# A recurrence that interleaves a projection: one of three projection tiles of a step moves behind the products

### What is the reference?

```python
def cell(h, x):
    gi = x @ W_ih + b_ih              # does not depend on h
    gh = h @ W_hh + b_hh
    i_r, i_z, i_n = jnp.split(gi, 3, axis=-1)
    h_r, h_z, h_n = jnp.split(gh, 3, axis=-1)
    r = jax.nn.sigmoid(i_r + h_r)
    z = jax.nn.sigmoid(i_z + h_z)
    n = jnp.tanh(i_n + r * h_n)
    h_new = (1.0 - z) * n + z * h
    return (h_new, h_new)
...
for e in range(N_EXPERTS):
    out = out + combine[:, e, None] * (x @ Wa[e] @ Wb[e])
```

### What was edited?

In the steps 1 to 61 of a block, one projection tile moves from ahead of the second half of the products to the end of the step. A usual step had two tiles ahead and one behind and now has one ahead and two behind; the seven steps with a fourth tile had three and one and now have two and two. Step 0 (none and two) and steps 62 and 63 (none) stay. The order of the tiles and their number in each step stay as well.

```diff
 def tile_schedule(steps, tiles):
 
     extra = {5, 13, 21, 29, 37, 45, 53}
-    counts = [(0, 2)] + [(3, 1) if t in extra else (2, 1) for t in range(1, steps - 2)] + [(0, 0)] * 2
+    counts = [(0, 2)] + [(2, 2) if t in extra else (1, 2) for t in range(1, steps - 2)] + [(0, 0)] * 2
     assert sum(a + b for a, b in counts) == tiles
```

### What did one profiled run look like?

How to read it: one execution, slowest core, us unless ns; L and a number is a source line. 1 busy time by engine, 2 the same in 40 slices (tenths; PEclk the granted TensorE clock), 3 DMA queues, 4 the chain that set the end, 5 groups by cost and what they waited for, 6 DMA issues and landing times. The chain is left out here.

```text
span 10527.1 us, 516114 instructions
## 1 busy us (share of the span) xinstructions
PE 10330.0 (98%) x224296; PEld 5969.7 (57%) x224320; DVE 5471.8 (52%) x29233; ACT 1279.3 (12%) x4704; POOL 44.3 (0%) x63
## 2 busy tenths in 40 slices
PE   7999999999999999999999999999999999988999
PEld 4555555555555555555555555555555555554444
DVE  4555555555555555555555555555555555553111
ACT  2111111111111111111111111111111111001110
POOL 0000000000000000000000000000000000000000
PEclk9999999999999999999999999999999999999999
DMA  6111111111111111111111111111111111002111
GB/s 143 38 39 41 36 42 37 40 39 40 40 39 39 37 42 38 41 39 39 39 40 39 37 41 37 40 41 39 39 40 37 38 42 37 16 10 82 48 51 45
DMA packets 997464, 443.60 MB, mean 42 GB/s; under 512 B 507680, under 2 KB 978720, under 8 KB 994080
## 3 DMA queue, kind: packets, MB, share of 16 engines
q1 hardware_dynamic: 992352, 397.12, 14.9%
q0 software_dynamic: 2752, 12.61, 0.4%
HBM read 325.66 MB, written 83.89 MB: 39 GB/s over the span
## 5 line engine op out<-in xcount | busy, mean ns | idle before, releaser
L437 PE MATMUL gh_ps<-w_hh_parts,h_parts 128*12 128x288 bf16 (+1 forms) x196608 | 8368.4, 327 | 121.2 <-DVE h_parts L362 61.0
L437 PEld LDWEIGHTS gh_ps<-w_hh_parts,h_parts 128*12 128x12 bf16 x196608 | 4804.5, 88 | 3392.5 <-DVE h_parts L362 380.8
L311 DVE STREAM_TRANSPOSE gh<-gh_ps 128x288 f32<-128x288 f32 (+1 forms) x2048 | 1192.5, 582 | 2530.5 <-PE gh_ps L437 2530.5
L456 PE MATMUL gi_ps<-x_t,w_ih_tile 128*32 128x256 f32 x24576 | 1658.3, 381 | 49.6 <-DMA w_ih_tile<-in_L_cond_W_ih 49.6
L408 ACT ACTIVATE gate<-pre 128x24 f32<-128x24 f32 (+1 forms) x2048 | 470.4, 230 | 7205.4 <-DVE pre L324 7205.4
L456 PEld LDWEIGHTS gi_ps<-x_t,w_ih_tile 128*32 128x32 f32 x24576 | 741.5, 111 | 637.9 <-DMA w_ih_tile<-in_L_cond_W_ih 56.3
L317 DVE TENSOR_REDUCE gh_sum<-gh 128x36 f32<-128x108 f32 (+1 forms) x2048 | 651.9, 318 | 71.0
L332 DVE TENSOR_TENSOR r_cand<-h_cand,gate 128x12 f32<-128x12 f32 (+1 forms) x2048 | 360.3, 176 | 610.5 <-ACT gate L408 610.5
L344 DVE TENSOR_TENSOR zn<-one_minus_z,cand 128x12 f32<-128x12 f32 (+1 forms) x2048 | 360.3, 176 | 428.7 <-ACT cand L411 427.8
L411 ACT ACTIVATE cand<-cand_in 128x12 f32<-128x12 f32 (+1 forms) x2048 | 441.7, 216 | 1112.9 <-DVE cand_in L335 1112.9
L759 PE MATMUL ps_u<-ht,wa 128*128 128x512 f32 x1024 | 449.4, 593 | 0.4
(11 more groups left out here) (75 smaller groups left out, 1189.7 us busy)
## 6 DMA issues: line engine op xcount, KB each, us to landing
w_ih_tile<-in_L_cond_W_ih SPq DMA_DIRECT2D x1548, 128.0 KB, 2.7
gi_scratch<-gi_stage SPq DMA_DIRECT2D x384, 128.0 KB, 1.9
gi<-gi_scratch SPq DMA_DIRECT2D x128, 384.0 KB, 4.6
x_raw<-in_x SPq DMA_DIRECT2D x272, 64.0 KB, 2.0
h_scratch<-h SPq DMA_DIRECT2D x512, 32.0 KB, 1.5
h_raw<-h_scratch SPq DMA_DIRECT2D x8, 2048.0 KB, 7.3
x_nat<-in_x SPq DMA_DIRECT2D x8, 2048.0 KB, 11.7
out<-y_out SPq DMA_DIRECT2D x64, 256.0 KB, 2.0
```

Source lines behind the costliest of these rows:

```text
L311: nc.vector.transpose(gh[k][:, :, :, :], ps[k][sp_][:, 0:GATES * n * Q].rearrange("p (q c i) -> p q c i", q=GATES, i=Q))\
L437: ins = nc.tensor.matmul(ps[k_out][t % 2][j * Q:j * Q + SPLIT * B, 0:GATES * (o1 - o0) * Q], h_parts[:, (t - 1) % 2, c, :, :].rearrange("p ...
L456: ins = nc.tensor.matmul(ps_i[m % 2][j * Q:(j + 1) * Q, 0:COLS], w_i[m % WR][:, c, j * Q:(j + 1) * Q], x_t[:, c, :, :].rearrange("p t b -> ...
```

### How fast was the old version?

| | |
|---|---|
| time before, median of 3 runs | 10521.09 us (10520.68 to 10523.95) |
| profiled execution, its own time | 10528.88 us |
| its span in the trace | 10527.1 us |
| TensorE busy with products | 10330.0 us, 98% |
| TensorE weight load (overlaps) | 5969.7 us, 57% |
| VectorE busy | 5471.8 us, 52% |
| ScalarE busy | 1279.3 us, 12% |
| recurrent products (L437) | 8368.4 us busy, 121.2 us idle before them |
| projection (L456) | 1658.3 us busy, 49.6 us idle before it |
| mean granted TensorE clock | 0.995 |

### What did the forecast say?

The prediction took TensorE's unbroken 9.10 us of work a step as the bound. From 10521.1 us it took 6.5 us (0.43 us a block, 15 looping blocks), giving 10514.6; it expected 10515 us, 10508 to 10523 in 8 of 10 cases.

### Did it help?

The edit hardly moved the run time (-0.21%).

The changed kernel took 10499.05 us in the median (10494.36 to 10504.73), the kernel before 10521.4 us beside it (10519.03 to 10524.76). The ratio is 0.9979 with a 95% interval of 0.9972 to 0.9986: 22 us faster, 15 to 29 by the interval.

The account below looks back on a forecast made before the run.

Parts of the forecast that it names:

- a saving of 6.5 us in step 62: End of each block: one tile fewer runs before step 62, then fills TensorE's wait there; 0.43 us a block, 6.5 us over 15.
- a usual step stays 9.10 us: Steady steps: TensorE's work stays 9.10 us, a tile costing 0.43 us in either place; the change acts only through waits.
- loses no cover: Second half's wait for part 1: the 8.70 us loop still contains the moved tile, so the slack of 0.40 us stays.
- The loss of 37 us: Rival, part 1 anchored to the step's start: 0.04 us late in some 915 steps, 10552 us with the saving; slower 0.05.
- One saving is left: Whole loop: no new wait in the 61 steps with tiles, and only the 6.5 us at step 62 to gain.
- TensorE never stands still in a steady step: Steady step of the kernel before: products and tiles follow one another without a wait, 9.10 us a step.
- gains 0.43 us of cover: End of the step: part 0 gets 0.43 us more cover from the moved tile; no saving was counted for it.

### Why was the prediction wrong?

The kernel got 22 us faster because VectorE is held up for 0.13 to 0.35 us in eight fixed steps of each block while it works on part 0 of the state, and the second end tile, the further tile between the end of one step's products and the start of the next step's, covers that: 20.0 us of the 25.4 us by which the loop is shorter in the traces. A further 6.4 us came from the one wait that had been forecast to go, and the other steps took 1 us more. The prediction had only a saving of 6.5 us in step 62, forecast 10515 us and gave a range down to 10508 us; 10499.05 us were measured.

- **That a usual step stays 9.10 us, since a tile costs 0.43 us wherever it stands, was right.** A step of the changed kernel takes 9.09 us, and the two end tiles 0.86 to 0.87 us.
- **That part 1 of the state, which the second half of a step's products waits for, loses no cover was right.** The loop from second half to second half takes 8.70 us without tiles, and the moved tile stays inside it. With one middle tile the second half of the products still starts 3.36 us after the first half began, 2.93 us of products and one tile of 0.43 us, in all usual steps from 2 to 60 of the changed kernel's trace. The loss of 37 us that was feared if part 1 hung on the start of the step did not come.
- **That one tile fills the idle time of step 62, which has no tiles of its own, was right**, at 6.4 us against 6.5 us: the wait of 0.29 us is gone.
- **That no other wait is there to be taken away ("One saving is left") was wrong; this is the step that failed.** The prediction said that TensorE never stands still in a steady step, from two steps around 3010 us that were none of the late ones. It saw that part 0, which the first half of the products waits for, gains 0.43 us of cover, and put that at nothing, without a price for it in the sum. By the two traces, the first products behind eight of the 61 steps with tiles had started 0.04 to 0.25 us late, and the cover was worth 20.0 us over 15 blocks.

The waits gave a sign of it before the change. The matmuls' own row had 61.0 us behind the pieces of the two parts, 34.6 of them in the last block, which has no tiles, and it says nothing of the late steps. But the weight loads, which stand ahead of the matmuls, had 380.8 us in 1140 waits, some 0.2 us in nearly every step of the loop: at the end of the step the pieces came only just in time. With the change it is 153.9 us in 287 waits. A late start of 0.2 us showed as no idle time of the matmuls, for the row of an end tile is 0.60 us long and the next matmul can start 0.43 us after it. The Trainium skill says, in "Perfetto Trace Analysis", section "Summary: the profiler window per engine type", that for TensorE the profile gives the start of the operand read and an estimated end. The trace agrees: the row of an end tile is 0.60 us long, while the next products start 0.43 us after it began. In the late step 6 they start 0.66 us after it, and 0.60 us of these count as busy. Of the 20.0 us that the eight steps lost in the trace before, 17.4 stood there as busy time of TensorE.

Three things show that the late steps are the cause. Each of the eight was longer than a usual step by VectorE's hold-up in it less 0.09 us, and none is longer with two end tiles, under the same hold-ups. With the tile moved in these eight steps alone, the kernel took 10503.68 us against 10523.38 us, so eight of the 61 moved tiles bring 20 us (8 to 27), where an even share would be 3 us; by its trace 15.3 us lie in the eight steps, and 5.2 us in steps whose tiles did not move. And with an operation of about 0.20 us more added to VectorE's work on part 0, the plan with one end tile took 10652.05 us and that with two 10531.87 us: 120 us apart, in place of 22.

With the tile moved in the 53 other steps alone, the kernel took 10530.71 us (0.9996 to 1.0014 of the time before). The late starts stayed, step 62 saved 6.5 us, and 11.6 us were lost in the steps behind the late ones, where one end tile and one middle tile met and the hold-up reached part 1. The two moves alone don't add up, for each leaves two tiles, or four, between the second halves of some neighbouring steps, where both full plans have three in usual steps. That loss had not been expected.

Of the 34.5 us between the two traced executions, 10.2 us fall before the first product of the recurrence, where the kernels do the same. That difference is not the change's: the first product starts anywhere from 134.2 to 145.1 us in the six traces.

### What carries over to other kernels?

Work that can stand in either of two places may cost the bottleneck engine the same in both, as the 0.43 us of a tile did here, but it is also cover for what the engine waits for there. Measure the cover of each wait as time to spare, over a whole turn of the loop and not over a few steps, and hold it against the longest delay of the engine that feeds it: 0.10 us to spare was not enough for hold-ups of 0.13 to 0.35 us. Read the waits of the weight loads beside those of the matmuls, and the starts of matmuls rather than their busy time.

### What did the runs show of the hardware?

VectorE's hold-ups depend on the place in its program. In one block of the kernel before, the instruction records of VectorE in the trace (those of its sequencer too), counted from the first L311 on, are about 3105 to a block. The hold-ups of the eight late steps stand at the records 314, 442, 698, 1082, 1466, 2234, 2490 and 2874, all of them 58 + 128 n. In some blocks of either kernel all stand one record further on, at 59 + 128 n. With one more operation in each step under the plan before, about 3169 records to a block, the steps 19, 24, 27, 37 and 50 started late beside step 6, and 9, 14, 22, 30, 46, 51 and 59 no longer did; the new ones stand at the records 954, 1210, 1338, 1850 and 2490, again all 58 + 128 n. Such a place costs nothing where it falls in a wait of VectorE, as for ScalarE's result (steps 1, 38 and 54 of the kernel before), or in the work on part 1, which has 0.40 us to spare (9.10 less 8.70 us; 11 of the 24 places of the block).

The page shows transfers of instructions beside them (section 3 of the kernel before: queue, packets, MB, share):

```profile
q8 instruction: 1774, 29.07, 1.1%
...
q14 instruction: 586, 4.80, 0.2%
```

A packet of q14 has 8.2 KB (4.80 MB over 586), one of q8 16.4 KB. The Trainium skill says, in "Runtime: NRT & Kernel Launch", section "Instruction fetch mechanics", that instructions are refilled in blocks of 16 KiB, 256 instructions, and that crossing one is "mostly hidden". The packets of q8 agree with that size, those of q14 are half of it, and the places of the hold-ups come every 128 records here and were not all hidden in the kernel before.

The times of the packets tie the two together. In the trace of the kernel before, a packet of q14 with 8192 bytes starts 0.58 to 0.93 us behind the start of the operation that was held up, in all 120 late steps of the 15 looping blocks (0.58 to 1.01 us in the changed kernel). In the other steps from 2 on, 13% have such a packet in the same stretch, from the start of VectorE's work on part 0 to 1.3 us behind its end. So the hold-ups stand at fixed places in VectorE's program, and each comes with a transfer of instructions. The packet starts behind the held-up operation, which was therefore not waiting for that packet to land. What in the refill holds the engine for 0.13 to 0.35 us stays open, as no run changed the program's place or its transfers alone.
